# Index scores of query groups 1 to 3 computed ahead and kept in DRAM, and a new order of work between the two layers

## The chip, the cores and the metric

The kernel runs on one core of a Trainium2 chip. The metric is the device time of one execution in microseconds; the time before is the median of three runs. The text uses these names: TensorE (PE) does matmuls and transposes, VectorE (DVE) and ScalarE (ACT) do element-wise work, GpSimd (POOL) helps a little, and SyncE (SP) does nothing here but issue DMA transfers, one after the other in program order.

## The reference, cut to what matters

Two layers are computed on 2048 tokens of 128 channels. The change is in the first layer's attention and in the passage from the first layer to the second.

```python
# layer 1: every query attends to its 64 best keys out of 1984, and to the last 64 keys
q, k, v = proj(wq, bq), proj(wk, bk), proj(wv, bv)           # 16 heads of 8 channels
q_idx = x @ wqi.T + bqi                                      # 2048 x 64
k_idx = x[:, :A] @ wki.T + bki                               # 1984 x 64
idx_scores = jax.nn.relu(einsum('bse,bae->bsa', q_idx, k_idx))   # 2048 x 1984
_, top_idx = jax.lax.top_k(idx_scores, 64)                   # which keys a query sees
weights = softmax(concat(scores of the 64 gathered keys, scores of the last 64 keys))
x = x + (weights @ v) @ wo.T + bo
# layer 2: ordinary 16-head attention over all 2048 tokens, then a top-1 choice of 8 experts
y = ln(x); y = y + _msa(ln1(y)); y = y + _moe_mlp(ln2(y)); out = x + y
```

## The kernel before, in words

**Tiles and groups.** The 2048 tokens are 16 tiles of 128 (`TILES`); four tiles make a query group of 512 (`QG`, `GROUPS` = 4, `TPG` = 4). Attention runs over the four groups in turn (`attention`, `group`). One group takes 64 steps (`GSTEPS`): four head quads of 16 steps. A step is `scores` (four matmuls), in the first layer also 16 small matmuls that add a large negative mask where a key is not chosen, and `weighted_values` of two steps before (four matmuls that add into the bank `Po[:, 0]`). ScalarE takes the exponentials in between.

**The copy that TensorE waits for.** After each head quad VectorE copies the bank `Po[:, 0]` out (`copy_outputs`, once per 16 steps, at steps 17, 33, 49 and 1 of the next group). The next quad's first `weighted_values` waits for it on the semaphore `s_po`. The text calls the four copies of a group copy 0 to copy 3.

**Index scores and masks.** To know which keys a query sees, VectorE scans 2048 index scores per query (`scan_chunk`, four chunks of 512 keys for a tile), takes the 64th largest (`take_top`) and writes a mask `Mq`. SyncE transposes the mask into `MT` with a DMA (`transpose_mask`). The masks of group 0 are made before attention begins; those of group g + 1 while TensorE attends to group g. In the kernel before, TensorE computes each chunk's index scores just in time, one matmul (two passes) in front of the steps of `TILE_STARTS` = (8, 19, 29, 39), and VectorE reads them from PSUM. A tile's scan is a serial piece of VectorE's program: of the four tiles, tile 0 stands before copy 0, tile 1 between copy 0 and copy 1, the chunks of tile 2 before copy 1 and its `take_top` after it, and tile 3 before copy 2:

```python
if c == COPIES - 1 and s != 2 * QSTEPS:
    take_top((g + 1) * TPG + tile)
if s % QSTEPS == 1 and s > 1:
    copy_outputs(G, s // QSTEPS - 1)
```

**Between the layers.** `second_prologue` projects keys, queries and values for the second layer group by group, takes window maxima (`second_windows`, `window_max`), and splits shifts into parts (`half_shifts`), which SyncE transposes and stores (`turn_half_shifts`, `store_half_shifts`) and loads back beside the queries (`load_q`). Keys and queries go through DRAM too (`store_keys`, `store_queries`, `load_k`).

Of the kernel before, what the change touches and what calls it, by code (L numbers as in the profile page):

```python
# [5 lines left out]
F32 = mybir.dt.float32  # L6
# [6 lines left out]
P = 128  # L13
# [41 lines left out]
GATHERS = 4  # L55
SHIFTS = 3 * TILES * H
SHIFT_STORES = 16 * (P // H)
HALVES = 2
SHIFTS_DONE = (SHIFT_STORES, SHIFT_STORES * (1 + HALVES))
# [50 lines left out]
def build(nc, in_, out):  # L110
    ctx = ExitStack()
    with ctx:
# [147 lines left out]
        def index_bank(t, c):  # L260

            return Sp[:, c, :] if t < TPG else Mi

# [9 lines left out]

        token_rows = nc.dram_tensor("token_rows", [S, 2 * D], F32).ap()


        s_x = [sem(f"tokens_loaded{g}") for g in range(GROUPS)]
# [59 lines left out]
        s_rank_ps = sem("token_ranks_ready")  # L337
        s_place = sem("one_hot_and_sums_then_slot_rows_ready")
        s_rows = sem("token_rows_stored")
        s_w1s = sem("first_layer_copied")  # L340
        s_w2s = sem("second_layer_copied")
# [7 lines left out]
        s_map = sem("slot_numbers_summed")  # L349
        s_index = sem("slot_sources_then_targets_ready")  # L350
# [37 lines left out]
        def _(sp):  # L388
# [24 lines left out]

            def store_queries(a, g):
# [38 lines left out]
            def store_half_shifts(u):  # L453
                sp.wait_ge(s_mst, 16 * (2 + u))
                for t in range(P // H):
                    sp.dma_start(md[1].rearrange("h s (u t q) -> u t h s q", u=HALVES, q=P)[u, t],
                                 half_turned[t * H:(t + 1) * H, u]).then_inc(s_md, 16)

            def load_q(G, hh, rows=True, shifts=True):
# [15 lines left out]
                if shifts:  # L475
                    if g == 0 and hh == 0:
                        sp.wait_ge(s_md, SHIFT_STORES * (a + 1))
# [47 lines left out]
            for g in range(GROUPS):  # L525
                for t in range(TPG):
                    transpose_mask(g * TPG + t)
                    if t == 1:
                        load_q(g, 0)
# [3 lines left out]
                with sp.If(fine == 0):  # L533
# [3 lines left out]
                    reload_shifts(0, g, care[g].qa)  # L537
            for g in range(GROUPS - 1):
# [41 lines left out]
        def _(pool):  # L580
# [53 lines left out]
            query_low(0)  # L634
            query_rest(1)
            guess(3, EARLY, TILES)
            query_low(1)
            guess(4, EARLY, TILES)
# [33 lines left out]
            pool.wait_ge(s_index, 1)  # L672
# [6 lines left out]
            pool.wait_ge(s_index, 2)  # L679
# [8 lines left out]
        def _(act):  # L688
# [81 lines left out]
            prologue()  # L770
            attention(0)
# [1108 lines left out]
```

## Time and profile before

| | |
|---|---|
| median of three runs | 1366.3 us (1364.12 to 1366.41) |
| the profiled execution | 1366.38 us, of which the span from first to last instruction is 1364.6 us |
| TensorE busy | 1188.5 us, 87% of the span |
| ScalarE busy | 1028.1 us, 75% |
| VectorE busy | 497.9 us, 36% |
| first layer's masks of group 0 | about 65 to 146 us |
| first layer's attention | about 150 to 711 us |
| passage between the layers | about 711 to 774 us |

Busy time is a share of the whole span. A stage is bounded by whichever engine or transfer others wait for in that stage, so the table says only where to look.

### The profile page before, as it was taken

What the parts mean: (1) busy time and instruction counts of PE and PEld (TensorE: products, weight loads), DVE (VectorE), ACT (ScalarE), POOL (GpSimd) and SP (SyncE); (2) the same over time, 40 slices, a digit from 0 to 9 for tenths busy, and PEclk for the clock granted to TensorE, in tenths of its full rate; (3) what the DMA queues carried; (4) which work ended last, traced back from release to release, by engine and by line L of the source; (5) the groups of instructions that cost most, each with busy time, mean ns of one, the idle gap of its engine ahead of it and who ended that gap; (6) DMA issues with size and microseconds to landing.
All of it is one profiled execution on the core that took longest, in us unless ns stands there. A gap on an engine that the chain in (4) does not pass through costs nothing.

```text
span 1364.6 us, 27668 instructions
## 1 busy us (share of the span) xinstructions
PE 1188.5 (87%) x11414; PEld 336.5 (25%) x11416; DVE 497.9 (36%) x2070; ACT 1028.1 (75%) x980; POOL 82.6 (6%) x93
## 2 busy tenths in 40 slices
PE   4842599999999999999996599999999999998485
PEld 2410122222222222222223111121111112211485
DVE  5899278606880678130006300010001003100543
ACT  2300488898789788989993399989999998998042
POOL 2100000000000000010002100000000001000076
PEclk9955699999999999999998799999999999999588
DMA  2752101101102011000002680000000001000041
GB/s 74 207 82 43 30 17 30 33 15 15 32 18 30 2 32 30 18 15 2 2 1 94 152 194 13 1 13 12 2 13 1 13 1 27 33 1 1 15 90 36
DMA packets 74709, 49.16 MB, mean 36 GB/s; under 512 B 42303, under 2 KB 70977, under 8 KB 74567
## 3 DMA queue, kind: packets, MB, share of 16 engines
q1 hardware_dynamic: 72646, 43.02, 13.9%
q0 software_dynamic: 1920, 4.20, 1.5%
q8 instruction: 95, 1.56, 0.5%
q14 instruction: 48, 0.39, 0.1%
HBM read 22.10 MB, written 16.65 MB: 28 GB/s over the span
## 4 chain that ended last, share of the span: by engine, by line
PE 65%; DVE 11%; issue 10%; ACT 9%; DMA 2%; POOL 1%; SPq 1%; POOLq 0%; DVEq 0%; ACTq 0%
PE Po L1071 28%; PE SX L1048 18%; ACT Pb L766 9%; PE SX L1057 7%; PE Po L971 3%; DVE cand L1541 3%; PE Po L1083 1%; PE SX L1236 1%; PE Po L1246 1%; DVE sw L1527 1%; DVE cand L1550 1%; POOL out L682 1%; PE Po L1096 1%; DVE Mq L1554 1%; DVE top L1549 1%
## 5 line engine op out<-in xcount | busy, mean ns | idle before, releaser
L766 ACT ACTIVATE Pb<-SX 128x1024 f32<-128x1024 f32 (+1 forms) x854 | 959.2, 1206 | 194.2 <-PE SX L1057 158.7
L1071 PE MATMUL Po<-Pb,VA 128*9 128x512 f32 x4096 | 537.6, 597 | 6.7 <-DVE OT L1641 4.7
L1048 PE MATMUL SX<-QA,KA 51*128 51x512 bf16 x2048 | 406.3, 388 | 31.2 <-ACT Pb L766 21.2
L1641 DVE COPY OT<-Po 128x512 f32<-128x512 f32 x32 | 22.1, 692 | 574.6 <-PE Po L1071 533.9
L1048 PEld LDWEIGHTS SX<-QA,KA 51*128 51x128 bf16 x2048 | 94.7, 93 | 512.8 <-ACT Pb L766 424.8
L1541 DVE MAX8 cand<-sw 128x8 f32<-128x32 f32 x1024 | 122.6, 195 | 2.2
L1057 PE MATMUL SX<-MT,masking 32*32 32x512 bf16 x4096 | 112.5, 388 | 0.7 <-issue 0.7
L1071 PEld LDWEIGHTS Po<-Pb,VA 128*9 128x9 f32 x4096 | 61.5, 88 | 172.7 <-issue 159.0
L605 POOL TENSOR_TENSOR rs<-ve,mhalf 128x12 f32<-128x12 f32 (+2 forms) x7 | 14.6, 2085 | 1056.6 <-DVE ve L1293 1056.6
L1527 DVE SCALAR_TENSOR_TENSOR sw<-Po,xy 128x512 f32<-128x512 f32 x48 | 33.2, 691 | 65.9 <-PE Po L971 62.8
L971 PE MATMUL Po<-kiT,qiT 64*128 64x512 f32 x96 | 53.9, 641 | 0.0
L1057 PEld LDWEIGHTS SX<-MT,masking 32*32 32x32 bf16 x4096 | 35.3, 88 | 74.8 <-issue 74.8
L789 ACT ACTIVATE attT<-SX,colb 128x128 f32<-128x128 f32 x24 | 11.0, 457 | 55.8 <-PE SX L1228 55.8
L971 PE MATMUL SX<-kiT,qiT 64*128 64x512 f32 x32 | 27.6, 972 | 25.7 <-DVE sw L1527 25.2
L1549 DVE MAX8 top<-cand 128x8 f32<-128x64 f32 (+3 forms) x112 | 36.7, 327 | 3.7
L1554 DVE TENSOR_SCALAR_CACHE_REDUCE Mq<-sw,top 128x2048 bf16<-128x2048 f32 x16 | 37.5, 2346 | 0.6
L1550 DVE MATCH_REPLACE8 cand<-top,cand 128x64 f32<-128x64 f32 (+3 forms) x112 | 34.7, 310 | 0.0
L1236 PE MATMUL SX<-attT,KA 128*128 128x128 f32 x192 | 27.1, 288 | 0.0
L1646 DVE RECIPROCAL rec<-Po 128x16 f32<-128x16 f32 x32 | 8.2, 257 | 51.3 <-PE Po L1083 51.3
L1246 PE MATMUL Po<-KA,Pb 128*128 128x128 f32 x192 | 26.1, 282 | 0.0
L977 PE MATMUL Po<-ident,fl 128*1 128x128 f32 x4 | 1.2, 296 | 28.2 <-DVE fl L1563 28.2
L1083 PE MATMUL Po<-ident,OT 128*128 128x128 f32 x128 | 21.6, 294 | 4.3 <-DVE att L1647 3.3
(219 smaller groups left out, 625.9 us busy)
## 6 DMA issues: line engine op xcount, KB each, us to landing
QA<-q_rows SPq DMA_DIRECT2D x32, 192.0 KB
KA<-k_rows SPq DMA_DIRECT2D x14, 384.0 KB, 10.9
k_rows<-Ks SPq DMA_DIRECT2D x40, 128.0 KB, 1.8
q_rows<-Qs SPq DMA_DIRECT2D x40, 128.0 KB, 1.9
MT<-in_w SPq DMA_DIRECT2D x16, 256.0 KB, 6.5
token_rows<-xy SPq DMA_DIRECT2D x4, 512.0 KB, 3.3
xy<-in_x SPq DMA_DIRECT2D x4, 256.0 KB, 3.5
k_rows<-Mq SPq DMA_DIRECT2D x8, 128.0 KB, 1.9
```

Source lines behind the costliest of these rows:

```text
L766: nc.scalar.activation(Pb[:, u % WRING:u % WRING + w, :], SX[:, u % RING:u % RING + w, :], ACT.Exp).then_inc(s_exp, 1)
L971: mm(index_bank(t, c)[:, 0:CHUNK], qiT[:, t * P:(t + 1) * P], kiT[:, c * CHUNK:(c + 1) * CHUNK], start=True, stop=True).then_inc(s_idx_ps, 1)
L1048: last = mm(SX[:, u % RING, :], KA[rows, j, kt * P:(kt + 1) * P], QA[rows, j, :], start=True, stop=a == 1, skip_group_check=True)
L1057: last = mm(SX[KEY_BLOCK * b:KEY_BLOCK * (b + 1), (4 * m + R) % RING, :], masking[rows, rows], MT[rows, g % 2, BLOCKS * g4 + b, :], start= ...
L1071: last = mm(Po[32 * R:32 * R + VW, 0, :], VA[:, BLOCKS * g4 + rr, 4 * hq + R, :], Pb[:, (4 * m + R) % WRING, :], start=(r == 0), stop=(r = ...
L1236: last = mm(Sp[:, j % 2, c * P:(c + 1) * P], w1s[:, j % 2, c * P:(c + 1) * P], xsT[:, j % 2, :], start=True, stop=True)
L1246: last = mm(Po[:, j % 2, 0:D], hT[:, j % 2, c * P:(c + 1) * P], w2s[:, j % 2, c * D:(c + 1) * D], start=(c == 0), stop=(c == 3), skip_grou ...
L1527: return v.scalar_tensor_tensor(out=sw[:, cols].rearrange("p (b n) -> p b n", n=P), in0=bank[:, 0:CHUNK].rearrange("p (b n) -> p b n", n=P ...
L1541: last = v.max(cand[:, 8 * at:8 * at + 8], sw[:, c * CHUNK + n:(c + 1) * CHUNK:CHUNK_STRIPES])
L1549: link(v.max(top8[:, :], best))
L1550: link(v.match_replace(best, top8[:, :], best, TAKEN))
L1554: link(v.tensor_scalar(Mq[:, t % 2, :], sw[:, :], top8[:, 7:8], None, ALU.is_lt, ALU.add, accum_out=masked_keys[:, t:t + 1]))
```

## The change

Four edits, all in one step.

1. **Index scores kept.** The index scores of the 12 tiles of groups 1 to 3 (`KEPT_TILES`, 48 chunks) are computed before attention, while VectorE scans the tiles of group 0. TensorE writes them alternately to two PSUM banks (`index_chunk_to_keep`), ScalarE copies them with a Relu into three buffers of `Pb`, and SyncE stores each tile, 1 MB, to a DRAM tensor (`keep_index_scores`). `KEPT_BESIDE` puts 3, 4, 4 and 1 kept tiles behind the chunks of tiles 0 to 3.
2. **Index scores loaded.** In attention a tile's scores are loaded from DRAM into `sw` (`load_index_scores`), once VectorE has finished with the tile before, since there is one `sw`. `scan_chunk` adds the tie-break term in place and scans as before. The 48 chunk matmuls leave attention.
3. **Between the layers.** Projections of groups 2 and 3, window maxima and the split of keys change order on TensorE, VectorE, ScalarE and GpSimd; the last group's keys are stored part by part (`store_last_keys`) and before the shifts; the shifts of one half are stored by one DMA, where there were eight.
4. **Semaphores** of the expert stage are merged (`s_ws`, `s_place`, `s_rank_ps`), with the same waits.

```diff
+            def keep_index_scores(n):
+                sp.wait_ge(s_kept, COPIES * (n + 1))
+                first = COPIES * (n % KEPT_BUFFERS)
+                sp.dma_start(index_rows[n].rearrange("p (c q) -> p c q", q=CHUNK), Pb[:, first:first + COPIES, :]
+                             ).then_inc(s_x[n % KEPT_BUFFERS], 16)
+
+            def load_index_scores(t):
+                n = t - TPG
+                if n == 0:
+                    for i in range(KEPT_BUFFERS):
+                        sp.wait_ge(s_x[i], KEPT_DONE)
+                sp.wait_ge(s_mq, t)
+                sp.dma_start(sw[:, :], index_rows[n]).then_inc(s_again, 16)
...
             for g in range(GROUPS):
                 for t in range(TPG):
+                    if g == 0:
+                        for n in range(sum(KEPT_BESIDE[:t]), sum(KEPT_BESIDE[:t + 1])):
+                            keep_index_scores(n)
                     transpose_mask(g * TPG + t)
+                    if g and t + 1 < TPG:
+                        load_index_scores(g * TPG + t + 1)
                     if t == 1:
                         load_q(g, 0)
                 load_q(g, 1)
...
+                if g + 1 < GROUPS:
+                    load_index_scores((g + 1) * TPG)
...
             load_q(GROUPS, 0, shifts=False)
+            store_last_keys()
+            load_k(1, 0, GROUPS - 1)
             turn_half_shifts(0)
-            store_keys(1, GROUPS - 1)
             store_half_shifts(0)
-            load_k(1, 0, GROUPS - 1)
             load_q(GROUPS, 0, rows=False)
...
+            for k in range(COPIES * KEPT_TILES):
+                n, c = divmod(k, COPIES)
+                act.wait_ge(s_kept_ps, k + 1)
+                if n >= KEPT_BUFFERS and c == 0:
+                    act.wait_ge(s_x[n % KEPT_BUFFERS], 16 + 16 * (n // KEPT_BUFFERS))
+                nc.scalar.activation(Pb[:, COPIES * (n % KEPT_BUFFERS) + c, :], X[:, k % 2, :], ACT.Relu
+                                     ).then_inc(s_kept, 1)
...
+            def index_chunk_to_keep(k):
+                t, c = divmod(k, COPIES)
+                if k >= 2:
+                    pe.wait_ge(s_kept, k - 1)
+                mm(X[:, k % 2, :], qiT[:, (TPG + t) * P:(TPG + t + 1) * P], kiT[:, c * CHUNK:(c + 1) * CHUNK],
+                   start=True, stop=True).then_inc(s_kept_ps, 1)
...
-                copy_index_scores(c, index_bank(t, c)).then_inc(s_idx, 1)
+                if t < TPG:
+                    dve.wait_ge(s_idx_ps, i + 1)
+                    copy_index_scores(c, Sp[:, c, :]).then_inc(s_idx, 1)
+                else:
+                    dve.wait_ge(s_again, 16 * (t - TPG + 1))
+                    kept = sw[:, c * CHUNK:(c + 1) * CHUNK].rearrange("p (b n) -> p b n", n=P)
+                    v.tensor_tensor(kept, kept, tie[:, c * BLOCKS:(c + 1) * BLOCKS, :], ALU.add).then_inc(s_idx, 1)
```

On TensorE, in the steps of group 0 of the first layer, the rows before show an index chunk (`L971`) in front of a step's scores, masks and values (`L1048`, `L1057`, `L1071`):

```order
L1071 MATMUL Po<-Pb,VA 9x512 x4
L971 MATMUL Po<-kiT,qiT 128x512
L1048 MATMUL SX<-QA,KA 128x512 x4
L1057 MATMUL SX<-MT,masking 32x512 x16
L1071 MATMUL Po<-Pb,VA 9x512 x4
L971 MATMUL Po<-kiT,qiT 128x512
```

After the change the chunks of group 0 (`L1012`) and the kept ones (`L1019`) stand together ahead of attention, in blocks:

```order
L1012 MATMUL SX<-kiT,qiT 128x512 x4
L1019 MATMUL SX<-kiT,qiT 128x512 x12
L1012 MATMUL SX<-kiT,qiT 128x512 x4
L1019 MATMUL SX<-kiT,qiT 128x512 x16
L1012 MATMUL SX<-kiT,qiT 128x512 x4
L1019 MATMUL SX<-kiT,qiT 128x512 x16
L1012 MATMUL SX<-kiT,qiT 128x512 x4
L1019 MATMUL SX<-kiT,qiT 128x512 x4
```

What moved: 48 chunk matmuls, from between the steps to four blocks, each ahead of the next tile's own chunks.

On SyncE, while the masks of group 1 are made (attention of group 0), the rows after show each load of scores behind the transpose of the mask that frees `sw`:

```order
L517 DMA_TRANSPOSE MT<-Mq 128x16x128 [waits mask_ready]
L510 DMA sw<-index_scores 128x2048 [waits mask_ready]
L517 DMA_TRANSPOSE MT<-Mq 128x16x128 [waits mask_ready]
L510 DMA sw<-index_scores 128x2048 [waits mask_ready]
L486 DMA QA<-q_rows 48x4x512 [waits scores_ready]
L486 DMA QA<-q_rows 48x4x512
L495 DMA QA<-shift_rows 3x4x512 x2
L517 DMA_TRANSPOSE MT<-Mq 128x16x128 [waits mask_ready]
L510 DMA sw<-index_scores 128x2048 [waits mask_ready]
```

Before, the transposes and the loads of `QA` stood there alone. Between the layers SyncE had, from the first transpose of shifts on:

```order
L450 DMA_TRANSPOSE MT<-MT 128x3x128 [waits shift_parts_ready]
L412 DMA k_rows<-Ks 128x512 [waits k_parts_ready]
L412 DMA k_rows<-Ks 128x512
L412 DMA k_rows<-Mq 128x512
L412 DMA k_rows<-Ks 128x512 x3
L456 DMA shift_rows<-MT 48x1x128 [waits shift_parts_transposed]
L456 DMA shift_rows<-MT 48x1x128 x7
L437 DMA KA<-k_rows 48x2x512 [waits scores_ready,k_rows_stored]
L437 DMA KA<-k_rows 48x2x512
```

and now has:

```order
L426 DMA k_rows<-Ks 128x512 [waits high_and_middle_parts_ready]
L426 DMA k_rows<-Ks 128x512 x2
L426 DMA k_rows<-Ks 128x512 [waits high_and_middle_parts_ready]
L426 DMA k_rows<-Ks 128x512
L426 DMA k_rows<-Mq 128x512 [waits k_parts_ready]
L451 DMA KA<-k_rows 48x2x512 [waits scores_ready,k_rows_stored]
L451 DMA KA<-k_rows 48x2x512
L464 DMA_TRANSPOSE MT<-MT 128x3x128 [waits shift_parts_ready]
L469 DMA shift_rows<-MT 8x48x128 [waits shift_parts_transposed]
```

What moved: the stores and the load of the last keys went ahead of the transpose, and the eight stores of shifts became one.

## Rows read from the trace of the kernel before

**Rows 1.** The page: the span.

```profile
span 1364.6 us, 27668 instructions
```

**Rows 2.** Timeline of TensorE, group 1: start us, us, what [idle before].

```profile
335.01 0.44 PE L1057 MATMUL SX<-MT,masking 32*32 32x512 bf16 x16
...
336.96 0.43 PE L1057 MATMUL SX<-MT,masking 32*32 32x512 bf16 x16
...
341.73 0.43 PE L1057 MATMUL SX<-MT,masking 32*32 32x512 bf16 x16
...
344.56 0.43 PE L1057 MATMUL SX<-MT,masking 32*32 32x512 bf16 x16
```

**Rows 3.** Timeline of VectorE, groups 0 and 1: copies (L1641), a tile's start (L1527).

```profile
192.25 0.69 DVE L1641 COPY OT<-Po 128x512 f32<-128x512 f32 x1
...
265.88 0.69 DVE L1641 COPY OT<-Po 128x512 f32<-128x512 f32 x1 [2.05 <-PE Po L1071]
...
298.22 0.69 DVE L1641 COPY OT<-Po 128x512 f32<-128x512 f32 x1 [27.82 <-PE Po L1071]
...
316.54 0.69 DVE L1527 SCALAR_TENSOR_TENSOR sw<-Po,xy 128x512 f32<-128x512 f32 x1 [1.39 <-issue]
...
336.49 0.69 DVE L1641 COPY OT<-Po 128x512 f32<-128x512 f32 x1
...
410.12 0.69 DVE L1641 COPY OT<-Po 128x512 f32<-128x512 f32 x1 [2.04 <-PE Po L1071]
```

**Rows 4.** Timeline of VectorE: one whole tile of group 0, start to mask.

```profile
88.79 0.69 DVE L1527 SCALAR_TENSOR_TENSOR sw<-SX,xy 128x512 f32<-128x512 f32 x1
...
99.03 0.27 DVE L1549 MAX8 top<-cand 128x8 f32<-128x64 f32 x1
...
107.67 0.09 DVE L1556 MEMSET Mq<- 128x32 uint32 x1
```

**Rows 5.** Landing of mask transposes; an issue's landing; GB/s, 40 slices of 1157 to 1167.

```profile
DMA to landing us min/median/max: 4.3/4.4/5.7
...
token_rows<-xy SPq DMA_DIRECT2D x4, 512.0 KB, 3.3
...
GB/s 0 0 0 0 0 16 315 352 348 279 360 348 340 348 356 291 360 340 336 360 352 336 352 352 148 0 0 0 0 0 0 0 0 0 0 0 0 0 0 0
```

**Rows 6.** Stage of group 0's masks: timeline, and a window (busy, PE clock, DMA share).

```profile
65.25 3.70 PE L971 MATMUL SX<-kiT,qiT 64*128 64x512 f32 x8 [0.52 <-DVE mx L1388]
...
73.01 2.07 PE L971 MATMUL SX<-kiT,qiT 64*128 64x512 f32 x2 [1.34 <-DVE sw L1527]
...
83.14 5.14 SPq L445 DMA_DIRECT2D shift_rows<-OT  x8
...
75.00:80.00 5.00, 4.09 (x5) 1.00 (x4) 4.90 (x35) 0.00 (x0) 0.00 (x0) 0.50 1.02 158
```

**Rows 7.** Windows of the passage: us, PE, PEld, DVE, ACT, POOL busy, PE clock, DMA, GB/s.

```profile
732.00:736.00 4.00, 0.52 (x2) 0.25 (x3) 3.55 (x11) 0.00 (x0) 0.21 (x1) 0.80 0.08 26
736.00:740.00 4.00, 4.00 (x9) 1.78 (x8) 1.41 (x3) 0.03 (x1) 0.00 (x0) 0.50 0.80 266
740.00:744.00 4.00, 3.23 (x18) 2.08 (x17) 0.69 (x1) 3.99 (x9) 1.16 (x1) 0.84 0.32 103
```

**Rows 8.** Timeline of the passage between the layers, all engines.

```profile
733.11 1.11 DVE L1347 TENSOR_SCALAR sw<-xy,mv,rs 128x128 f32<-128x128 f32 x4
...
749.57 0.79 SPq L412 DMA_DIRECT2D k_rows<-Ks  x2
...
757.59 1.21 SPq L450 DMA_TRANSPOSE MT<-MT  x1
...
763.96 5.07 SPq L456 DMA_DIRECT2D shift_rows<-MT  x8
...
769.13 0.99 SPq L437 DMA_DIRECT2D KA<-k_rows  x2
...
774.31 1.46 PE L1048 MATMUL SX<-QA,KA 51*128 51x512 bf16 x6 [6.17 <-DMA KA<-k_rows]
```

More of the change, by code:

```diff
@@ L412, in store_keys, with store_last_keys @@
                     sp.dma_start(kd_[a][:, slot, cols], src).then_inc(s_kd, 16)
+            def store_last_keys():
+                g = GROUPS - 1
+                cols = slice(g * QG, (g + 1) * QG)
+                for part, ready in enumerate((4 * (GROUPS + g) + 1, 4 * (GROUPS + g) + 3, None)):
+                    if ready is None:
+                        sp.wait_ge(s_ks, 2 * GROUPS)
+                    else:
+                        sp.wait_ge(s_round, ready)
+                    for slot in range(SLOTS):
+                        if K_PART[slot] == part:
+                            src = Ks[:, part, cols] if part < 2 else Lo[:, 1, cols]
+                            sp.dma_start(kd_[1][:, slot, cols], src).then_inc(s_kd, 16)
             def store_queries(a, g):
@@ L770, in _ @@
             prologue()
+            for k in range(COPIES * KEPT_TILES):
[5 more added lines that the diff above has]
+                                     ).then_inc(s_kept, 1)
+            for i in range(KEPT_BUFFERS):
+                act.wait_ge(s_x[i], KEPT_DONE)
             attention(0)
@@ L914, in second_norms, with second_windows @@
                 mm(X[0:H, 1, :], hmask[:, :], sqk[g % 2], start=True, stop=True).then_inc(s_kn_ps, 1)
-            def second_windows(g):
+            def second_windows(first, last):
                 pe.wait_ge(s_kbd, 3)
-                pe.wait_ge(s_round, 4 * (GROUPS + g) + 4)
-                for t in range(g * TPG, (g + 1) * TPG):
+                pe.wait_ge(s_round, 4 * (GROUPS + (last - 1) // TPG) + 4)
+                for t in range(first, last):
                     if t >= 2:
@@ L1190, in _ @@
             prologue()
-            for t in range(1, TPG):
-                for c in range(COPIES):
-                    index_chunk(t, c)
+            for t in range(TPG):
+                if t:
+                    for c in range(COPIES):
+                        index_chunk(t, c)
+                for k in range(COPIES * sum(KEPT_BESIDE[:t]), COPIES * sum(KEPT_BESIDE[:t + 1])):
+                    index_chunk_to_keep(k)
             pe.wait_ge(s_idx, 4 * TPG)
+            pe.wait_ge(s_kept, COPIES * KEPT_TILES)
             transpose_comparison(0)
@@ L1221, in _ @@
                           stop=(t == TILES - 1), skip_group_check=True)
-            last.then_inc(s_map, 1)
+            last.then_inc(s_rank_ps, 1)
             def transpose_slots(j):
@@ L1469, in key_low, with second_windows @@
                                 ).then_inc(s_ks, 1)
-            def second_windows(g):
-                for t in range(g * TPG, (g + 1) * TPG):
+            def second_windows(first, last):
+                for t in range(first, last):
                     window_max(1, t, Mi if t % 2 else Sp[:, 3, :])
```

100 lines of the change are left out of this document (49 added, 51 removed).

## The prediction

> **What bounds the kernel now.** I read the page first, for the span of 1364.6 us [rows 1], to which the execution adds 1.8 us; that execution, 1366.4 us, agrees with the median of 1366.3. Then I read the timeline stage by stage, because the change touches three stages with different limits.
>
> In the first layer's attention TensorE goes from step to step without a gap. The reader is to see the distance between the mask matmuls of successive steps: 1.95 us in a plain step (335.01 to 336.96), 2.83 us in one that carries an index chunk (341.73 to 344.56) [rows 2]. A chunk costs the path 0.88 us, and 48 of them 42 us.
>
> VectorE is idle more than half of this stage, but it isn't free. In group 1 copy 0 starts at 336.49 with no idle time before it [rows 3]: the mask of tile 0 had only just been finished, and TensorE needs that copy. So VectorE's program of four tiles and the copies between them is a second chain, nearly as long as TensorE's.
>
> Before attention, from 65 to 146 us, VectorE alone is the limit. A tile takes from 88.79 to 107.76, which is 19.0 us: 10.2 for four chunks (to 99.03), 8.7 for the top 64 and the mask [rows 4]. TensorE mostly waits there, and its clock is at 0.50 of full speed, the 1.2 GHz level [rows 6].
>
> Between the layers TensorE waits 6.17 us for a load until 774.31 [rows 8]; SyncE's queue is what ends last.
>
> **Attention of the first layer: the gain that TensorE could have.** Without chunks TensorE could reach a copy 31.1 us after the last one (16 x 1.944, the distance of rows 2 unrounded). If nothing else were late, the stage would lose 42 us.
>
> **Attention: the wait that is added.** The single `sw` can be loaded only when the mask before is done, and SyncE issues that mask's transpose first. So after each mask VectorE stands still for a latency L before the next tile of the same group. No row shows a 1 MB load behind a transpose. From rows: a mask's transpose lands after 4.4 us, and bulk transfers run at about 350 GB/s, so 1.05 MB take 3.0 us behind it [rows 5]; with 0.1 us of signalling L = 7.5 us. From below, L can't be less than the 4.4 us if the two run in order on the queue; from above, the slowest bulk rate in the trace is 158 GB/s at a full DMA share [rows 6], which makes the load 6.6 us and L 11.1. I take 7.5, because a row of scores is 8 KB in one piece and the 350 GB/s are of transfers in large pieces too, while the 158 are of small ones.
>
> The adding of the tie-break term has the same shape as the PSUM operation that it replaces, which takes 0.69 us [rows 4]; I leave a tile at 19.0 us. Then:
> - Group 0. Copy 0 stood at 192.25 and comes 4 x 0.88 earlier, 188.7. Tile 1 runs 189.5 to 208.4; tile 2 starts at 215.9, and copy 1, behind its chunks, at 226.1, where TensorE was ready at 219.8. The mask is done at 235.6, tile 3 runs 243.1 to 262.1, and copy 2 follows it at 262.1. Before it was 265.88 [rows 3]: 3.8 us gained of 14.
> - Groups 1 and 2. From copy 0 to copy 2: three L (22.5), two whole tiles (38.0), chunks, copy and top of tile 2 (10.2 + 0.75 + 8.7), together 80.2 us. Before it was 410.12 - 336.49 = 73.6 [rows 3]: 6.5 us lost. The stretch from copy 3 of the group before to copy 0 was 336.49 - 298.22 = 38.3; now tile 0, whose load was issued long before, needn't wait for its chunk (the 1.39 us of idle at 316.54) and takes 19.0: 16.9 + 19.0 = 35.9, a gain of 2.3 [rows 3]. Net 4.2 us lost in each.
> - Sum: -3.8 + 4.2 + 4.2 = +4.6 us. Its slope is steep: two L are exposed in group 0 and three in groups 1 and 2, so 8 us for each microsecond of L. It breaks even at L = 6.9.
>
> In groups 1 and 2 TensorE then idles about 12 us at copy 1. The passage shows what that does: after a stretch with 0.52 us of work in 4, the clock was 0.80 and then 0.50, and it was back only after some 6 us of work (0.84 in the third window) [rows 7]. Six microseconds at the lower level cost 3 us, but from copy 1 to copy 2 VectorE needs 36 us to TensorE's 31, so this hides behind VectorE.
>
> **Stage of group 0's masks.** 48 chunks, 48 copies and twelve 1 MB stores are added beside 76 us of VectorE work. A chunk costs TensorE 3.70/4 = 0.9 us at the full clock and 1.7 to 2.1 at half [rows 6]. ScalarE's copy of one bank is below TensorE's 0.9 and is hidden; it was idle. What isn't hidden is the order of SyncE: the eight stores of shifts occupy it from 83.14 to 88.3 [rows 6], so the first store of scores is issued at 88.3 and lands at about 93.2 (3.0 us of data and 1.8 around it, as the 512 KB of rows 5 need 3.3 for 1.5 of data). Three buffers are full by then, TensorE waits some 8 us, and its clock falls. The 14 chunks left of kept tiles 3 to 6 run from 94.0, four of them at 1.7 and ten at 0.88: until 109.7. Only then come the chunks of tile 2, ready at 110.7, where VectorE would start at 107.9: 2.9 us late. For tile 3 the same sum gives 128 against 130, in time. From below: 0, if the clock doesn't fall (14 x 0.88 from 94 is 106.3). From above: all 30 remaining chunks at 1.72 delay tiles 2 and 3 together by about 20 us. I take +2.9. The masks' transposes, now behind stores, still land long before their buffers are needed.
>
> **Passage between the layers.** VectorE ends staging at 734.2 in both (733.11 + 1.11). Behind it now come one rest (0.7), one norm (0.7), four maxima at TensorE's pace (3.6) and the low part of group 2's keys (0.7), so SyncE can store those at 740.5 and not at 749.57 [rows 8]. From that store to the transpose of shifts SyncE took 8.0 us; now six stores of the last keys (2.9) and the wait for them to land before `load_k` (about 5) stand between: transpose at 757.4, as before. But it lands sooner, after 4.4 instead of 6.4, since the big loads have left the queue; the one store of shifts takes 2.5 us where eight took 5.07 us to issue; and the keys are already loaded. Attention starts at about 762 + 2.3 + 2.5 = 766.8, against 774.31: -7.5 us. From below -12, if the keys land while other stores are issued; from above -4, if the maxima run late. VectorE's flag, near 760, isn't last.
>
> The merged semaphores cost nothing: the increments come in the order of one engine's program.
>
> **Sum.** +4.6 + 2.9 - 7.5 = 0.0: 1366.4 us, no change.
>
> One rule speaks against even this. The Trainium skill (DMA: Bandwidth & Descriptors, section Measured) lists a 1 MB load at 6.15 us of transfer. By it, as an estimate, L would be 10.7 and the sum +25 us, 1392, close to the rival of slow loads below; this trace's bulk row, 350 GB/s, doesn't agree, though its shapes are others.
>
> **Rivals.**
> - *The loads are quicker than I say, or the passage saves more.* With L = 6.5 the first layer ends 8 us sooner: 1358. For: long rows. Against: transposes that landed at up to 5.7 us [rows 5]. Chance 0.19.
> - *The loads hide.* If VectorE never held a copy back, the sum is -42 + 2.9 - 7.5: 1320. It needs L below about 1.5 us, where a transpose alone lands after 4.4. Chance 0.05.
> - *Slow loads, and slow stores with them.* At 158 GB/s L is 11.1: +29 in attention, and twelve stores of 6.6 us from 88.3 on end at 168 instead of by 146: some +20. 1415 with both, 1395 with the loads alone. It decides from L = 7.8 on, where the sum passes what a measurement can tell. For: the row of 158. Against: those are small pieces. Chance 0.10.
> - *TensorE's clock stays low beside the masks of group 0,* +20 us there: 1384. For: the clock is 0.50 in the whole stage before. Against: there TensorE was mostly idle, and after 6 us of unbroken work it recovered [rows 7]. Chance 0.08.
>
> **How the numbers follow.** The forecast has 0.58. Its own range is L from 6.7 to 8.3 (6 us either way) and 3 us for the other stages: 1357 to 1376. About 0.2% (2.7 us) is what a measurement of this kernel can tell from no change. Within the 0.58 I give 0.17 faster, 0.24 the same, 0.17 slower. Faster in all: 0.17 + 0.19 + 0.05 = 0.41; same 0.24; slower 0.17 + 0.10 + 0.08 = 0.35. A range of 1352 to 1384 leaves out the hidden loads, slow loads and some of the low clock, less than 0.2.
>
> **What would show it.** Groups 1 and 2 of the first layer should last about 147 us, as before or a little longer, though no chunk stands in them. VectorE should be idle until the load of `sw` before tiles 1, 2 and 3, 7.5 us each, and TensorE should idle until VectorE's copy: about 6 us at copy 1 of group 0, 12 in groups 1 and 2, 3 to 5 at copy 2. Tile 2 of group 0's masks should start some 3 us late. The second layer's attention should begin about 63.5 - 7.5 = 56 us after the last copy of the first layer. I am wrong if `sw` lands in under 6 us or over 9, or if TensorE has no waits at the copies.

## The result and the profile after

The changed kernel takes 1399.8 us (median of four runs, 1398.9 to 1407.1), against 1366.4 us for the kernel before on the same chip: a ratio of 1.026 (of the means), 95% interval 1.0224 to 1.0296. It is slower by some 33 us. No change was forecast, with a range of 1352 to 1384. The profiled execution has a span of 1398.5 us where [rows 1] had 1364.6.

The page's first lines, of the changed kernel:

```profile
span 1398.5 us, 27736 instructions
...
PE 1223.0 (87%) x11414; PEld 345.4 (25%) x11416; DVE 494.9 (35%) x2070; ACT 1056.8 (76%) x1028; POOL 84.1 (6%) x93
```

TensorE is busy for longer than before (1188.5 us) with nearly the same work. That is the first sign of a low clock. The 33.9 us between the spans lie in four places, by the first score matmuls and the last copy of each layer:

| | before | after | difference | forecast |
|---|---|---|---|---|
| attention of the first layer begins | 150.3 | 176.0 | +25.7 | +2.9 |
| its length, to the last copy | 560.6 | 575.6 | +15.0 | +4.6 |
| last copy to the second layer's attention | 63.4 | 57.6 | -5.8 | -7.5 |
| from there to the end | 590.3 | 589.3 | -1.0 | 0 |

**The stage of group 0's masks.** Windows of the changed kernel: us, then busy time of TensorE, its weight loads, VectorE, ScalarE and GpSimd with counts, TensorE's clock, DMA share, GB/s.

```profile
82.00:86.00 4.00, 4.00 (x11) 1.74 (x10) 3.62 (x17) 0.61 (x2) 0.00 (x0) 1.00 0.16 29
...
90.00:94.00 4.00, 1.62 (x2) 0.83 (x3) 3.82 (x26) 1.09 (x2) 0.00 (x0) 0.50 1.01 391
...
110.00:114.00 4.00, 4.00 (x6) 1.36 (x5) 0.00 (x0) 1.64 (x3) 0.00 (x0) 0.50 0.64 262
...
158.00:162.00 4.00, 4.00 (x6) 1.60 (x5) 3.93 (x28) 1.19 (x2) 0.00 (x0) 0.50 0.01 0
```

Up to 86 us the clock is 1.00 (2.4 GHz), and eleven passes touch a window of 4 us. From 90 us on it is 0.50 (1.2 GHz), and six touch one, although TensorE fills the windows without a pause. [rows 6] showed 0.50 in this stage too. The prediction put that down to a TensorE that mostly waited, but in the window shown there (75 to 80 us) it was busy for 4.09 of 5 us with these same 64-row matmuls. Here it has some 70 us of unbroken work (92.4 to 164.4) and the clock doesn't rise. In the timeline, L1012 are the chunks of group 0's tiles and L1019 the kept ones; two rows of VectorE follow:

```profile
71.22 11.03 PE L1019 MATMUL SX<-kiT,qiT 64*128 64x512 f32 x24 [0.55 <-DVE fli L1460]
...
92.38 24.26 PE L1019 MATMUL SX<-kiT,qiT 64*128 64x512 f32 x28 [4.98 <-ACT Pb L810]
116.43 7.03 PE L1012 MATMUL SX<-kiT,qiT 64*128 64x512 f32 x8
123.26 27.51 PE L1019 MATMUL SX<-kiT,qiT 64*128 64x512 f32 x32
```

```profile
118.45 0.69 DVE L1579 SCALAR_TENSOR_TENSOR sw<-SX,xy 128x512 f32<-128x512 f32 x1 [9.25 <-PE SX L1012]
...
152.58 0.69 DVE L1579 SCALAR_TENSOR_TENSOR sw<-SX,xy 128x512 f32<-128x512 f32 x1 [15.17 <-PE SX L1012]
```

Twelve kept chunks took 11.03 us at the full clock, fourteen took 24.26 at half. VectorE waits 9.25 us for tile 2's chunks and 15.17 for tile 3's, 24.4 together: the stage's loss, but for 1.4 us by which it began later.

**Attention.** What VectorE and TensorE waited for in the whole execution: us in total, times, the longest.

```profile
DVE sw L1594 <- DMA sw<-index_scores: 74.4, 9, 9.7
...
PE Po L1119 <- DVE OT L1698: 48.5, 12, 14.6
```

The second row answers to 4.7 us in nine waits before. One exposed load in group 1, on VectorE (L1613 ends a mask, L1698 is copy 0, L1594 the first addition of tile 1) and on SyncE:

```profile
359.40 0.09 DVE L1613 MEMSET Mq<- 128x32 uint32 x1
359.44 0.69 DVE L1698 COPY OT<-Po 128x512 f32<-128x512 f32 x1
367.46 0.69 DVE L1594 TENSOR_TENSOR sw<-sw,xy 128x512 f32<-128x512 f32 x1 [7.32 <-DMA sw<-index_scores]
```

```profile
359.52 1.80 SPq L517 DMA_TRANSPOSE MT<-Mq  x1
361.37 1.12 SPq L510 DMA_DIRECT2D sw<-index_scores  x1
```

Mask to next tile is 8.0 us here (359.49 to 367.46). Nine waits are counted; the longest, 9.7, is ahead of the very first tile, and the other eight are the exposed loads, 64.7 us or 8.1 each (8.2 from mask to tile, with the copy that stands inside some). Copies 0 to 3 of the group stand at 359.44, 404.75, 441.43 and 474.10, and the next copy 0 at 510.11, so a group lasts 150.7 us where [rows 3] and the next copy 0 of the kernel before (479.65) gave 143.2. Copy 0 to copy 2 takes 82.0 us instead of 73.6, copy 3 to copy 0 takes 36.0.

**The passage.** The last copy of the first layer, VectorE's last operation of staging, the first store of group 2's keys, the transpose and the load of shifts, and the first scores:

```profile
751.64 0.69 DVE L1698 COPY OT<-Po 128x512 f32<-128x512 f32 x1 [28.70 <-PE Po L1119]
...
776.64 1.11 DVE L1395 TENSOR_SCALAR sw<-xy,mv,rs 128x128 f32<-128x128 f32 x4
...
784.83 0.90 SPq L413 DMA_DIRECT2D k_rows<-Ks  x2
...
801.99 1.20 SPq L464 DMA_TRANSPOSE MT<-MT  x1
...
807.09 0.56 SPq L495 DMA_DIRECT2D QA<-shift_rows  x2
...
809.23 1.04 PE L1096 MATMUL SX<-QA,KA 51*128 51x512 bf16 x4 [6.21 <-DMA QA<-shift_rows]
```

Against [rows 8]: the store of keys comes 33.2 us after the last copy instead of 38.7, the transpose 50.4 instead of 46.7, the first scores 57.6 instead of 63.4. TensorE now waits for the shifts, no longer for `KA`.

### The profile page after: what moved, and what is told of

Read it like the earlier page. It is cut to its first block, busy times and chain, and to the rows that moved or that the text cites. A ratio compares the mean times of both kernels' runs of the same rounds, so it can differ in the third digit from the quotient of the medians.

```text
span 1398.5 us, 27736 instructions
## 1 busy us (share of the span) xinstructions
PE 1223.0 (87%) x11414; PEld 345.4 (25%) x11416; DVE 494.9 (35%) x2070; ACT 1056.8 (76%) x1028; POOL 84.1 (6%) x93
## 4 chain that ended last, share of the span: by engine, by line
PE 46%; DVE 21%; issue 12%; ACT 9%; DMA 7%; POOL 3%; SPq 2%; POOLq 0%; DVEq 0%; ACTq 0%
PE Po L1119 19%; PE SX L1096 12%; ACT Pb L800 9%; DVE cand L1598 7%; PE SX L1105 4%; PE SX L1019 4%; DMA sw<-index_scores 4%; DVE cand L1607 2%; DVE Mq L1611 2%; DVE top L1606 2%; DVE sw L1594 2%; POOL KA L710 2%; PE Po L1131 1%; POOL out L716 1%; DMA OT<-OT 1%
## 5 line engine op out<-in xcount | busy, mean ns | idle before, releaser
L1119 PE MATMUL Po<-Pb,VA 128*9 128x512 f32 x4096 | 546.1, 606 | 52.8 <-DVE OT L1698 48.5
L1096 PE MATMUL SX<-QA,KA 51*128 51x512 bf16 x2048 | 381.1, 391 | 31.4 <-ACT Pb L800 21.3
L1698 DVE COPY OT<-Po 128x512 f32<-128x512 f32 x32 | 22.0, 688 | 580.9 <-PE Po L1119 540.6
L1096 PEld LDWEIGHTS SX<-QA,KA 51*128 51x128 bf16 x2048 | 85.3, 94 | 545.1 <-ACT Pb L800 478.5
L810 ACT ACTIVATE Pb<-SX 128x512 f32<-128x512 f32 x48 | 28.5, 597 | 81.9 <-PE SX L1019 73.1
L1019 PE MATMUL SX<-kiT,qiT 64*128 64x512 f32 x96 | 71.7, 928 | 5.5 <-ACT Pb L810 5.0
L1594 DVE TENSOR_TENSOR sw<-sw,xy 128x512 f32<-128x512 f32 x48 | 32.5, 678 | 74.4 <-DMA sw<-index_scores 74.4
L1019 PEld LDWEIGHTS SX<-kiT,qiT 64*128 64x128 f32 x96 | 25.9, 280 | 49.4 <-ACT Pb L810 27.9
L1607 DVE MATCH_REPLACE8 cand<-top,cand 128x64 f32<-128x64 f32 (+3 forms) x112 | 34.8, 310 | 0.0
L710 POOL DMA_INDIRECT KA<-token_rows,Mq x24 | 23.2, 966 | 33.0 <-DVE Mq L1875 26.0
```

The source lines that it names most:

```text
L710: nc.gpsimd.indirect_dma_start(slots[:, j, :], None, token_rows, bass.IndirectOffsetOnAxis(slot_source[:, j:j + 1], 0)).then_inc(s_gat[j % ...
L810: nc.scalar.activation(Pb[:, COPIES * (n % KEPT_BUFFERS) + c, :], X[:, k % 2, :], ACT.Relu).then_inc(s_kept, 1)
L1019: mm(X[:, k % 2, :], qiT[:, (TPG + t) * P:(TPG + t + 1) * P], kiT[:, c * CHUNK:(c + 1) * CHUNK], start=True, stop=True).then_inc(s_kept_ps, 1)
L1096: last = mm(SX[:, u % RING, :], KA[rows, j, kt * P:(kt + 1) * P], QA[rows, j, :], start=True, stop=a == 1, skip_group_check=True)
L1119: last = mm(Po[32 * R:32 * R + VW, 0, :], VA[:, BLOCKS * g4 + rr, 4 * hq + R, :], Pb[:, (4 * m + R) % WRING, :], start=(r == 0), stop=(r = ...
L1594: v.tensor_tensor(kept, kept, tie[:, c * BLOCKS:(c + 1) * BLOCKS, :], ALU.add).then_inc(s_idx, 1)
```

## The experiments

The questions were: what holds the clock down (a gap in TensorE's work, or something in the work itself), whether the exposed load explains the attention, and what the passage is worth by itself. All kernels but the two marked start from the changed kernel. The runs are from several chips, on which the median of the kernel before lay between 1364.8 and 1366.4 us. Each ratio is to the kernel before on the same chip; a difference between two of the new kernels in microseconds carries that spread of some 1.6 us.

### The gap moved: the stores of scores before those of shifts

In the changed kernel TensorE stopped at 87 us because ScalarE had no free buffer: the first store was issued at 87.57, behind eight stores of shifts.

```diff
             for hq in range(QUADS):
                 load_k(0, hq)
+            for n in range(KEPT_BESIDE[0]):
+                keep_index_scores(n)
             store_shifts()
```

> The first three stores of kept scores are issued as soon as each is copied, ahead of the transpose and the eight stores of shifts; nothing else differs from the changed kernel. Theory A (a gap lowers the clock and the chunks behind it don't raise it again): in the changed kernel TensorE stood still for 5.0 us at 87 us because the first store was issued only at 87.57, and its clock was 0.50 from 90 to 182 us. Without that gap TensorE stays at 1.00 from 66 us on, tile 2 starts at about 108 and tile 3 at about 127, attention at about 152 instead of 176.0, and the whole is 1376, 24 us below the changed kernel. Theory B (this stage would have a low clock anyway, as it had in the kernel before, where windows at 75 to 80 us read 0.50): tile 2 and tile 3 start as late as now and the time stays at 1400. Between the two, if gaps further on (TensorE waits for the scan of a tile) lower the clock later: 1376 to 1400, with tile 2 in time and tile 3 late.

Measured: 1404.6 us, median of five (1387.0, and four from 1402.5 to 1407.1), ratio 1.0289, 1.0266 to 1.0312. Moving the gap gained nothing. The profiled run was the one of 1387.0; there the clock held through the place of the first gap and fell in another one, of 6.12 us, that begins at 97.8 us (0.90 in the window from 98 to 102, 0.50 behind it). The edit doesn't remove the wait for a buffer, it moves it behind the eight stores of shifts, which are now issued from 90.0 us. So the kernel ran once more, for a second trace:

> The kernel of stores_first once more, for a second trace, because its profiled run took 1387.0 us and its other four 1402 to 1407. Theory: with 64-row chunks the clock may fall at any time from about 70 us on, gap or no gap, and then stays at 0.50 until attention. The second trace shows about 1404, with the fall near 70 us behind less than 1 us of idle time, and attention beginning at about 183. Rival: the four slower runs lost their time elsewhere, and attention begins at 167 as in the first trace.

Measured: 1400.5 us. TensorE's timeline and windows of that run:

```profile
65.02 3.70 PE L1014 MATMUL SX<-kiT,qiT 64*128 64x512 f32 x8 [0.52 <-DVE mx L1438]
68.70 0.27 PE L916 MATMUL SX<-ident,fl 128*1 128x128 f32 x1
69.52 18.63 PE L1021 MATMUL SX<-kiT,qiT 64*128 64x512 f32 x24 [0.55 <-DVE fli L1462]
```

```profile
66.00:70.00 4.00, 3.45 (x9) 1.29 (x8) 3.26 (x10) 0.00 (x0) 0.00 (x0) 1.00 1.05 167
70.00:74.00 4.00, 4.00 (x8) 1.58 (x7) 3.93 (x29) 1.79 (x3) 0.00 (x0) 0.75 1.02 162
74.00:78.00 4.00, 4.00 (x6) 1.55 (x5) 3.93 (x26) 1.24 (x3) 0.00 (x0) 0.50 1.04 156
```

The clock falls at about 72 us, inside a run of chunks that has no gap, with waits of 0.52 and 0.55 us ahead of it. Attention begins at 181.8. The theory that the gap is the cause is dead: a gap can be the moment of the fall, but the clock falls without one (also in the trace of the load ahead of the transpose, below, where the window from 70 to 74 us reads 0.66), and nothing in this stage raises it again. What scatters between runs is the moment of the fall.

### The shape: 128 rows instead of 64

The operands `qiT` and `kiT` have 64 rows, the width of the index projection. Here 64 rows of zeros are added.

```diff
-        kiT = sb("kiT", [IDX, S], F32)
-        qiT = sb("qiT", [IDX, S], F32)
+        kiT = sb("kiT", [P, S], F32)
+        qiT = sb("qiT", [P, S], F32)
...
+            v.memset(qiT[IDX:P, :], 0.0)
+            v.memset(kiT[IDX:P, :], 0.0)
```

> The operands of the index chunks get 128 rows instead of 64, the upper 64 filled with zeros, so the scores are the same. The gap of 5 us at 87 us stays. Theory A (the gap alone matters, whatever the shape): the clock stays at 0.50 behind it, and the time is 1400, as the changed kernel. Theory C (the clock doesn't rise because these matmuls use only half of the rows): the clock is back at 1.00 within some 6 us behind the gap, as it was after the projections of the passage, tile 2 starts at about 110, attention at about 154, and the time is about 1378. If a chunk costs more with 128 rows, the first kept chunks would show it: over 0.95 us each at clock 1.00.

Measured: 1376.2 us (1373.0 to 1377.2), ratio 1.0071, 1.005 to 1.0093: 23.6 us below the changed kernel. The timeline and the windows behind its gap:

```profile
72.63 11.05 PE L1019 MATMUL SX<-kiT,qiT 128*128 128x512 f32 x24 [0.55 <-DVE fli L1460]
...
94.23 15.38 PE L1019 MATMUL SX<-kiT,qiT 128*128 128x512 f32 x28 [5.40 <-ACT Pb L810]
```

```profile
90.00:94.00 4.00, 0.00 (x0) 0.00 (x0) 3.86 (x19) 0.42 (x1) 0.00 (x0) 0.84 0.98 378
94.00:98.00 4.00, 3.77 (x5) 1.67 (x6) 3.93 (x26) 1.26 (x3) 0.00 (x0) 0.50 1.04 410
98.00:102.00 4.00, 4.00 (x9) 1.24 (x7) 3.93 (x31) 2.25 (x4) 0.00 (x0) 0.81 1.00 254
102.00:106.00 4.00, 4.00 (x10) 1.38 (x10) 3.62 (x17) 2.53 (x5) 0.00 (x0) 1.00 0.92 375
```

The same gap, the same fall to 0.50, and the clock is back after some 5 us of work, as [rows 7] had shown for the projections. Fourteen chunks take 15.38 us instead of 24.26, tile 2 starts at 110.70 and tile 3 at 129.76 without waiting for a chunk, and attention begins at 153.2. The attention itself stays at 574.9 us. The added rows hold zeros, so the useful work is the same; what changed is the shape. Why the shape matters, no run shows. Twelve chunks at the full clock take 11.05 us against 11.03: each costs the same.

The same order of stores in this kernel:

> Chunks over 128 rows and the first three stores ahead of the shifts: the gap of 5.4 us is gone too. If the shape of the chunks alone decides whether the clock comes back (what rows128 showed), the gap costs nothing, since 5 us at the lower level hide behind VectorE: 1376, as rows128, attention beginning at about 153. If the gap does cost something beside the shape, up to 3 us less: 1373.

Measured: 1375.9 us (1373.9 to 1377.5), ratio 1.0073, 1.0056 to 1.009. The gap isn't gone, as was expected; it stands later:

```profile
105.76 3.67 PE L1021 MATMUL SX<-kiT,qiT 128*128 128x512 f32 x4 [6.13 <-ACT Pb L812]
```

The clock reads 0.54 in the window from 102 to 106 us and 1.00 again from 110 us on, and attention begins at 153.2 as before. So it doesn't matter where the gap stands. That it costs nothing beside 128-row chunks follows from another run: without any kept score, in the next kernel, attention doesn't begin sooner (153.7).

The same operands in the kernel before (first of the two marked):

> The kernel before, its index chunks over 128 rows with the upper 64 zero, nothing else changed. In group 0's stage VectorE is the limit and in attention the clock is at 1.00 already, so the shape should be worth nothing without the kept scores: 1365, within 0.2% of the kernel before. Rival: if the 64-row chunks held the clock or the pace down in the kernel before as well, it is faster, by up to 3 us in the stage.

Measured: 1374.0 us (1372.9 to 1374.6), ratio 1.0065, 1.0048 to 1.0082. That is 8.5 us slower, and no theory expected it. The trace puts the loss in two places. VectorE's two fills stand at the start (1.76 us each) and shift everything: the first scan is at 73.03 instead of 69.74. And between the steps of attention a chunk is dearer:

```profile
1.50 1.76 DVE L1719 MEMSET qiT<- 64x2048 f32 x1 [0.47 <-issue]
...
198.89 0.43 PE L1057 MATMUL SX<-MT,masking 32*32 32x512 bf16 x16
...
201.82 0.43 PE L1057 MATMUL SX<-MT,masking 32*32 32x512 bf16 x16
```

A step with a chunk lasts 2.93 us instead of the 2.83 of [rows 2]; 48 times 0.105 is 5.0 us of the 5.8 by which attention is longer (566.4). From the last copy on, this trace is 2.7 us shorter than that of the kernel before, so the two places agree with the 8.5 only roughly. In the changed kernel the chunks have left attention, so only the 3 us at the start remain, and they are part of the 1376.2.

### The load ahead of the transpose, and in four pieces

```diff
+                    if g and t + 1 < TPG:
+                        load_index_scores(g * TPG + t + 1)
                     transpose_mask(g * TPG + t)
-                    if g and t + 1 < TPG:
-                        load_index_scores(g * TPG + t + 1)
```

> In attention SyncE issues the load of a tile's scores ahead of the transpose of the mask before, instead of behind it; both wait for the same mask. Theory of the exposed load: between a mask and the next tile VectorE stands 7.9 to 8.9 us in the changed kernel, of which about 3 us are the transpose that goes first. With the load first it is about 5 us, and with 8 exposed loads in the three groups (2, 3 and 3) the time falls by 8 x 3 = 24 us, to 1376, groups 1 and 2 lasting about 142 us each instead of 151. Rival (the transfer and not the order is slow: the load shares the DMA engines with the transpose either way): VectorE still waits about 8 us per tile, and the time is 1400. If the transposes come too late for their use instead, TensorE would wait for MT at the start of a group.

Measured: 1380.1 us (1377.3 to 1384.6), ratio 1.0106, 1.0075 to 1.0137. Attention fell from 575.6 to 552.8 us, though this run lost its clock early and began attention only at 182.9. The same load as above, and VectorE's waits for all of them:

```profile
359.19 0.09 DVE L1613 MEMSET Mq<- 128x32 uint32 x1
...
365.59 0.69 DVE L1594 TENSOR_TENSOR sw<-sw,xy 128x512 f32<-128x512 f32 x1 [5.66 <-DMA sw<-index_scores]
```

```profile
DVE sw L1594 <- DMA sw<-index_scores: 56.0, 9, 9.1
```

Without the first, the eight exposed loads cost 46.9 us, 5.9 each: 2.2 of the 8.1 are gone, not three, 17.8 us in all. The rest of the gain lies between copy 2 and copy 3, now 31.2 us in each group instead of 33.8, 32.7 and 32.6. These 5.4 us are the low clock behind TensorE's waits at copy 2: in group 1 the window from 444 to 448 us read 0.68 in the changed kernel, and here those from 435 to 444 read 1.00.

```diff
-                sp.dma_start(sw[:, :], index_rows[n]).then_inc(s_again, 16)
+                for c, done in enumerate((s_again, s_x[0], s_x[1], s_x[2])):
+                    keys = slice(c * CHUNK, (c + 1) * CHUNK)
+                    sp.dma_start(sw[:, keys], index_rows[n][:, keys]).then_inc(done, 16)
```

> As load_first, and the load of a tile's scores is cut into four of 256 KB, each with its own semaphore, so that the scan of the first 512 keys starts when only these have landed. Theory of the exposed load, 8 us for each microsecond of L: load_first took 22.8 us out of the attention by some 3 us of L; here the wait of the first chunk should be about 3 us instead of 5, which is another 8 x 2 = 16 us: 1364. Rival (what is exposed is the fixed part of a DMA and not its data): the wait stays at about 5 us and the time at 1380. Second rival: issuing four loads, one after the other, delays the later chunks, so VectorE waits at chunk 2 or 3 instead.

Measured: 1361.0 us (1359.2 to 1369.0), ratio 0.9979, 0.9953 to 1.0006. The waits:

```profile
DVE sw L1599 <- DMA sw<-index_scores: 32.2, 9, 7.0
```

The eight fell to 3.2 us each and attention to 537.3 us, and VectorE never waited at a later piece. It is 15.5 us for the expected 16, although the waits fell by 21.7: copy 2 now waits for TensorE in all three groups, so not every microsecond counts any more. The interval of the ratio holds 1, so this kernel isn't told apart from the kernel before.

### Two buffers: no exposed load

`xT` isn't read in this attention. Tiles with odd numbers are loaded into it, one whole tile ahead of their use.

```diff
+                sp.wait_ge(s_mq, max(t - 1, TPG))
+                sp.dma_start((xT if t % 2 else sw)[:, :], index_rows[n]).then_inc(s_x[0] if t % 2 else s_again, 16)
...
+                    if g and t + 2 < TPG:
+                        load_index_scores(g * TPG + t + 2)
```

> As the changed kernel, with a second buffer for loaded scores: tiles with odd numbers use xT, which nothing reads in this attention. A load is issued a whole tile (19 us) ahead of its use. Operands of the chunks have 64 rows. Theory: no load is exposed, VectorE waits for none after the first, copies 1 to 3 come at TensorE's own pace of 31.15 us, and copy 0 comes 36.0 us after copy 3 of the group before (VectorE's tail and tile 0). Groups: 132, 129.4, 129.4, 126.4, together 517 against 575.6 in the changed kernel, 58 us less: 1342. The stage of group 0's masks stays long (attention begins between 167 and 183), so the time scatters by some 5 us. Rival (the loads are only one of two limits, and the clock's drops or the DMA traffic hold the groups near 143 as in the kernel before): about 1376.

Measured: 1342.6 us (1339.2 to 1349.3), ratio 0.9854, 0.9828 to 0.9881. The copies of group 1, with copy 3 of the group before ahead of them:

```profile
308.08 0.69 DVE L1706 COPY OT<-Po 128x512 f32<-128x512 f32 x1 [26.75 <-PE Po L1120]
344.06 0.69 DVE L1706 COPY OT<-Po 128x512 f32<-128x512 f32 x1
375.19 0.69 DVE L1706 COPY OT<-Po 128x512 f32<-128x512 f32 x1 [1.15 <-PE Po L1120]
406.25 0.69 DVE L1706 COPY OT<-Po 128x512 f32<-128x512 f32 x1 [2.60 <-PE Po L1120]
437.50 0.69 DVE L1706 COPY OT<-Po 128x512 f32<-128x512 f32 x1 [26.73 <-PE Po L1120]
```

Copies 1, 2 and 3 wait for TensorE, 31.1 to 31.3 us apart. Only copy 0 has no idle time: there VectorE is late. Attention is 516.2 us long, 59.4 less. So the chunks' 42 us were there to be had, and more, as soon as no load was exposed. Attention begins at 177.1 here, with the clock at 0.50 as in the changed kernel.

### Both cures, and better

> Both cures together: index chunks over 128 rows (upper 64 zero), and two buffers for the loaded scores. If the two costs are separate, as the theory has it (23 us of stage from the clock, 58 us of attention from exposed loads), the time is 1376.2 - 57.5 = 1319, below the kernel before by 47 us, and the attention begins at about 153. Rival (the two are linked, the same clock or DMA limit): 1340 or more.

Measured: 1320.0 us (1317.3 to 1321.4), ratio 0.9669, 0.9653 to 0.9685. Attention from 153.5, 518.1 us long. The two costs are separate and add.

```diff
-TILE_STARTS = (8, 19, 29, 39)
-COMPARE_STEP = 51
+TILE_STARTS = (13, 19, 34, 45)
+COMPARE_STEP = 58
...
-                            if c == COPIES - 1 and s != 2 * QSTEPS:
+                            if c == COPIES - 1 and s % QSTEPS:
```

> As rows128_two, and VectorE's order in attention is changed: the top 64 of tile 0 stand behind copy 0 and those of tile 3 behind copy 2, the comparison at step 58 instead of 51. Theory: what is left of VectorE's chain is copy 0, 36.0 us behind copy 3 where TensorE needs 31.15; with 8.7 us moved behind it the copy comes in TensorE's time: 4.85 us less in each of groups 1 and 2 and some 2 us in group 0, 12 us in all: 1307. Rival (the moved work makes copy 1, or the comparison at the end of a group, late instead): 1319 or more, with a wait at copy 1 or at the first step of the next group.

Measured: 1315.4 us (1314.6 to 1318.0), ratio 0.9644, 0.963 to 0.9658. It is 4.5 us better than the last kernel instead of 12, and 3.4 of them are in attention (514.6 for 518.1). The trace says why, at copies 3 and 0:

```profile
413.86 0.69 DVE L1706 COPY OT<-Po 128x512 f32<-128x512 f32 x1 [13.12 <-PE Po L1120]
...
448.66 0.69 DVE L1706 COPY OT<-Po 128x512 f32<-128x512 f32 x1 [7.55 <-issue]
```

VectorE is idle ahead of copy 0, and the copy starts 0.1 us after the end of the quad's last matmul (447.49 + 1.04), so it now comes in TensorE's time. That is 34.8 us after copy 3 and not 31.15: the transposes and the projection of the group before stand in TensorE's program there. The chain of 36.0 us had only 1.2 us to give. The kernel before shows the 34.8 already, at copies 3 and 0 of its last group, where VectorE makes no masks:

```profile
584.53 0.69 DVE L1641 COPY OT<-Po 128x512 f32<-128x512 f32 x1 [26.73 <-PE Po L1071]
...
619.28 0.69 DVE L1641 COPY OT<-Po 128x512 f32<-128x512 f32 x1 [3.02 <-PE Po L1071]
```

Last, GpSimd instead of VectorE fills the zeros:

> As rows128_two_starts, but GpSimd instead of VectorE fills the upper 64 rows of the two operands with zeros, between its first guess of the deviations and the fill of VA. In the kernel before with 128 rows VectorE's two fills of 1.76 us stood at the start and every later step came 3.3 us late (first scan at 73.03 instead of 69.74). GpSimd stood idle there for over 20 us. Theory: those 3 us come back: 1315.4 - 3 = 1312.5, the first scan of group 0 at about 70. Rival (the start is bounded by something else, or GpSimd's fills come late for VectorE's values): 1315 to 1318.

Measured: 1314.9 us (1314.4 to 1317.8), ratio 0.963, 0.9617 to 0.9643, 50 us below the kernel before and not to be told from the last kernel's 1315.4. The 3 us didn't come back, as the first scan is still at 72.77. The conversion that VectorE runs beside GpSimd's fills took 2.66 us instead of 1.23, and the next 1.87 instead of 0.11:

```profile
13.91 1.80 POOL L647 MEMSET kiT<- 64x2048 f32 x1
...
14.13 2.66 DVE L1797 TENSOR_SCALAR xy<-xy 128x2048 f32<-128x2048 int32 x1
...
15.77 2.98 POOL L649 MEMSET VA<- 128x2304 f32 x1
...
16.90 1.87 DVE L1799 TENSOR_SCALAR rank<-rank 128x8 f32<-128x8 int32 x1
```

The first ends 1.08 us after the fill of `kiT` (at 15.71), the second with the fill of `VA` (18.77 and 18.75). So each looks as if it had waited for a fill to end.

### The passage alone

The kernel before with the third edit of the change and none of the others (second of the two marked).

> The kernel before, with the new order between the layers alone: last keys first, shifts of a half stored by one DMA, window maxima and splits in their new places. No scores are kept. Theory: the passage is worth what the two traces show, 57.6 us from the last copy of the first layer to the first scores of the second against 63.4: about 6 us, so 1360.5. Rival (the passage of the changed kernel was shorter only because of what came ahead of it, or the gain is given back in the second layer, whose attention began sooner but whose later loads did not): within 0.2% of 1366.4.

Measured: 1360.1 us (1358.7 to 1362.3), ratio 0.9958, 0.9943 to 0.9973. Its 5.4 us agree with the 5.8 read from the two traces. In its own trace the passage lasts 57.3 us for 63.4, and from there to the end it is 588.5 us for 590.3, so nothing is given back in the second layer.

## Why the prediction was wrong, step by step

- **Stage of group 0's masks: the step that failed.** "The 14 chunks left of kept tiles 3 to 6 run from 94.0, four of them at 1.7 and ten at 0.88." All fourteen ran at 1.7, and so did the 28 chunks of L1012 and L1019 behind them. The gap was forecast (8 us, measured 5.0) and so was the fall. The recovery was taken from [rows 7], where the projections, 128-row matmuls, raised the clock; these have 64 rows, which [rows 6] showed ("64*128") and the argument passed over. It also passed over that in the window of [rows 6] TensorE was busy for 4.09 of 5 us at 0.50. The kernel with 128 rows shows the forecast as it would have been: tile 2 late by nothing, attention at 153.2, 1376 us. The upper bound in that step, +20 us, and the rival built on it (1384, chance 0.08) were the mechanism that came true, at +24. "After 6 us of unbroken work it recovered" was the argument against that rival, and it doesn't carry over to this shape. The Trainium skill (TensorE: Matmul & The Clock Gate, Part 1) says that sustained busyness takes the clock to 2.4 GHz. For the 128-row matmuls the trace agrees (back at 1.00 some 5 us after 94.2); for the 64-row ones it doesn't, at 0.50 through some 70 us of unbroken work.
- **The exposed load: right in kind, too small.** L was put at 7.5 us; the eight exposed ones are 8.2 on average. TensorE's waits came where they were forecast: 6.6, 14.2 and 14.6 us at copy 1 (forecast 6, 12 and 12) and 3.1 to 4.0 at copy 2 (forecast 3 to 5). Copy 0 to copy 2 took 82.0 us, forecast 80.2; copy 3 to copy 0 took 36.0, forecast 35.9. The slope of 8 us for each microsecond counted the waits alone. In the first step the low clock came on top (17.8 us of waits and some 5.4 of low clock for 22.8 of attention), and the slope flattened after it, where copies came in TensorE's time: 575.6, 552.8, 537.3, and 516.2 with no wait at all. The sum 4.4 + 3.0 + 0.1 had the terms wrong: the load didn't wait for the transpose to land. It was issued 1.5 to 1.9 us after the mask, as soon as SyncE had issued the transpose (2.9 us once), and landed 5.9 us after that in the median. The Trainium skill (DMA: Bandwidth & Descriptors, section Measured) has 6.15 us of transfer for 1 MB, in a row for loads that GpSimd issues; by it, as an estimate, L was 10.7. The landing here is close to that figure, but the transpose ahead of it overlapped, so 8.2 us and not 10.7 stood between mask and tile.
- **The clock in attention.** The drop at copy 1 was forecast, and that it hides behind VectorE. It hid up to copy 2. But TensorE waits at copy 2 as well, the window behind it reads 0.68, and from there to copy 3 nothing hides it: 32.7 us instead of 31.25. With group 0 it is about 4 us of the 10 that attention was longer than forecast. Another 6 are L: 4 in groups 1 and 2, and 2 in group 0 up to copy 2, where the two waits from mask to tile were 7.9 and 8.9 us.

```profile
442.23 1.07 PE L1119 MATMUL Po<-Pb,VA 128*9 128x512 f32 x8 [4.04 <-DVE OT L1698]
```

```profile
444.00:448.00 4.00, 4.00 (x51) 0.72 (x53) 0.43 (x2) 2.05 (x3) 0.00 (x0) 0.68 0.35 65
```

- **Passage.** Forecast -7.5, measured -5.8. The store of group 2's keys came 33.2 us after the last copy instead of 29.6, which is 3.6 late; from the store to the transpose 17.2 us as forecast (16.9); from there to the first scores 7.2 instead of 9.4. Most of the 3.6 is staging: the forecast took its end over from the kernel before, 23.3 us after the last copy, and it came after 26.1 (776.64 + 1.11). The maxima and the key split behind it took 7.1 us for 6.3.
- **Semaphores: nothing.** From the second layer's start to the end it is 589.3 us against 590.3.
- **"The loads hide", 1320, chance 0.05.** Not in the changed kernel. With a second buffer and 128 rows it is what happens, at 1320.0, and for the reason given there: TensorE waits for VectorE's copies only 3.8 us in all. Attention is 42.5 us shorter than before, for 42. That the total agrees to the tenth is luck, since the other terms differ (+3.2 for +2.9, -6.3 for -7.5, and -0.8 behind them).

The sum was 0. With the stage at +25.7 (of which 1.4 is an earlier shift), attention at +15.0, the passage at -5.8 and -1.0 behind it, it is +33.9.

**What stays open.** The runs show that the clock comes back with 128-row chunks and not with 64-row ones, and that it can fall in the midst of the latter. They don't say why, nor at which number of rows that changes: in attention, where 51-row and 32-row matmuls stand between 128-row ones, the clock did come back (0.50 from 182 to 186 us, 1.00 from 190 us). Nor do they say what decides the moment of the fall, since the same kernel lost its clock at about 101 us in one run, after 31 us of 64-row chunks at 1.00, and at 72 in another.

## What to carry over

A recovery of TensorE's clock that one trace shows holds for the shape of matmul in that trace; compare rows as well as busy time before using it on another. Work that is taken off a path and sent through DRAM comes back as latency if one buffer serves it: count the exposed loads and their slope, and look for a tensor that is dead in that stage before giving the idea up. And when a late engine is cured, ask what the other engine has in its own program at that place, as the 34.8 us at copy 0 show.

## What the runs showed of the hardware that was not expected

- 64-row f32 matmuls didn't lift TensorE's clock from 0.50 in some 70 us of unbroken work (over 90 in the second trace of the moved gap), and it could fall to 0.50 in the midst of them; the same work over 128 rows, half of it zeros, was back at 1.00 within about 5 us, at the same cost per chunk (11.05 against 11.03 us for twelve).
- Between the bf16 steps of attention the 128-row form costs 0.105 us more per chunk than the 64-row form.
- VectorE's conversion of 128x2048 elements took 2.66 us beside the fills of GpSimd, against 1.23 without them, and an operation of 0.11 us took 1.87 and ended with a fill.
- A mask's transpose issued right behind a 1 MB load kept SyncE 5.1 to 5.7 us at its issue, where it took 1.5 to 1.9 (once 2.9) with the load behind it.
